# A graph network on sorted edges: first-layer messages summed by one-hot products, with the dense edge matrix built in the same pass, and counting with slots innermost

### Which function is being tuned?

```python
edge_index = jnp.stack([src, dst])
h = jnp.maximum(_layernorm(x), 0.0)
x = x + _L0_gnn_ref(h, edge_weight, ..., src, dst)      # weighted sums by dst and by src, gate
h = jnp.maximum(_layernorm(x), 0.0)
x = x + _L1_gnn_ref(h, edge_index, edge_attr_32, ...)
...
def _L1_gnn_ref(x, edge_index, edge_attr, u, batch, W1, b1, W2, b2, W3, b3, W4, b4):
    row, col = (edge_index[0], edge_index[1])
    e = jnp.concatenate([x[row], edge_attr], axis=1)
    e = jax.nn.relu(e @ W1 + b1) @ W2 + b2
    s = jax.ops.segment_sum(e, col, num_segments=x.shape[0])
    cnt = jax.ops.segment_sum(jnp.ones((e.shape[0],), e.dtype), col, num_segments=x.shape[0])
    agg = s / jnp.maximum(cnt, 1.0)[:, None]
    h = jnp.concatenate([x, agg, u[batch]], axis=1)
    return jax.nn.relu(h @ W3 + b3) @ W4 + b4
...
# L3, three times: a sum of weighted source rows, then two small products with a batch norm
    msg = x[src] * edge_atten
    agg = jax.ops.segment_sum(msg, dst, num_segments=n)
    h = agg + x
...
```

### What was edited?

- `prepare` lays its one-hot tiles out with four slots innermost (before, sixteen). The matmul by destination now makes the counts alone (49 columns instead of 196). The sum of weights by destination moves to `take_slots`, which gathers records of three words instead of two, and runs right after `prepare`.
- `edges1_windowed` takes the place of `edges1`. It multiplies the attributes with their weights into PSUM, adds the gathered rows on VectorE, takes the Relu on ScalarE, and sums by destination with a float32 product per tile: the activations times a one-hot of 96 columns, in a window that starts at a place known beforehand (16 nodes a unit, 40 of slack). Every four units VectorE adds the window to an accumulator that stays in SBUF. The product with `W2` comes once at the end, on nodes instead of edges, and writes `ends` itself, so that no scan is stored or gathered.
- The same loop builds the dense matrix that `scatter_rows` built: one node tile an iteration, 16 groups of 12 placing matmuls, each copied out by ScalarE. `scatter_rows` is gone.
- The matrix lies in DRAM by node tile and in quarters, so a chunk is read in seven pieces of 3584 bytes a partition.
- Edges outside of their window count as a reason for the general path. `prepare_general` is the `prepare` of before, for that path.

```diff
...
+WIN = 96
+SLACK = 40
+HALF_W = 3 * 16 + WIN
+RW = 3
...
-        self.at = dram("at", [NBLK + 1, CHUNKS, P, 2 * NB, CHI, CAP])
+        self.at = dram("at", [NT, CHUNKS, P, 4, CHI, CAP // 2])
...
+def prepare(c, slots, x_in, src_cols, dst_cols, ew_cols, dst_seq, dst_prev, src_rows, attr_g):
...
+            g.iota(window_i[:, :], pattern=[[16, EC // GT], [0, GT]], base=-SLACK, channel_multiplier=0)\
+                .then_inc(made, 1)
...
+            v.tensor_tensor(c.dloc[:, :], dst_i[:, :], window_i[:, :], ALU.subtract).then_inc(falls, 1)
...
+            v.tensor_scalar(fall[:, :], c.dloc[:, :], 0.0, None, ALU.is_lt).then_inc(falls, 1)
+            v.wait_ge(falls, 4)
+            v.tensor_reduce(c.fall_sum[:, 1:2], fall[:, :], AX, ALU.add).then_inc(falls, 1)
+            v.wait_ge(falls, 5)
+            v.tensor_scalar(fall[:, :], c.dloc[:, :], float(WIN - 1), None, ALU.is_gt).then_inc(falls, 1)
+            v.wait_ge(falls, 6)
+            v.tensor_reduce(c.fall_sum[:, 2:3], fall[:, :], AX, ALU.add).then_inc(falls, 1)
...
+            with v.Fori(0, ITERS) as i:
+                for k in range(2):
+                    n = i * 2 + k
+                    def of(a):
+                        return a[:, bass.ds(n * ST, ST)].rearrange("p (q e) -> p q e", e=UQ).unsqueeze(2)
+                    v.wait_ge(binned, n - 1 + LEAD)
+                    for w in range(2):
+                        v.tensor_tensor(hot[w][k][:, 0, :, :, :],
+                                        bcast(slots.values[:, 0:NT, :].unsqueeze(1), [P, TQ, NT, UQ]),
+                                        bcast(of(hi[w]), [P, TQ, NT, UQ]), ALU.is_equal).then_inc(oh_made, 1)
+                    for w in range(2):
+                        v.tensor_tensor(oh[w][k][:, :, :, :],
+                                        bcast(slots.values[:, :, :].unsqueeze(1), [P, TQ, P, UQ]),
+                                        bcast(of(lo[w]), [P, TQ, P, UQ]), ALU.is_equal).then_inc(oh_made, 1)
+                    v.wait_ge(oh_made, n * 7 + 1 + LEAD)
+                    for p in range(PARTS):
+                        v.tensor_tensor(hot[0][k][:, 1 + p, :, :, :], hot[0][k][:, 0, :, :, :],
+                                        bcast(of(parts[:, p, :]), [P, TQ, NT, UQ]), ALU.mult).then_inc(oh_made, 1)
...
+                    for t in range(ST):
+                        q, e = t // UQ, t % UQ
+                        pe.matmul(out_bins, oh[0][k][:, q, :, e], hot[0][k][:, 1:1 + PARTS, q, :, e],
+                                  start=False, stop=False, skip_group_check=True)
+                        mm = pe.matmul(in_bins, oh[1][k][:, q, :, e], hot[1][k][:, 0, q, :, e],
+                                       start=False, stop=False, skip_group_check=True)
+                    mm.then_inc(binned, 1)
...
+def take_slots(c, slots, recs):
...
+            v.tensor_copy(c.cnt[:, :], in_bins).then_inc(step, 1)
+            v.tensor_reduce(deg[:, 1, :], out_bins.rearrange("p (j n) -> p n j", j=PARTS), AX, ALU.add)\
+                .then_inc(added, 1)
...
+            v.tensor_tensor(slot_w[:, :, :], weight, slot_m[:, :, :], ALU.mult).then_inc(step, 1)
+            v.wait_ge(step, 17)
+            v.tensor_reduce(deg[:, 0, :], slot_w[:, :, :], AX, ALU.add).then_inc(step, 1)
...
+def edges1_windowed(c, slots, W1, W2):
...
+            with g.Fori(0, ITERS) as i:
+                for u in range(UN):
+                    k = u // SG
+                    super_in, slot_free = g.to_reg(i * 2 + k + 1), g.to_reg(i * 8 + u + 1 - 8 + LEAD)
+                    g.wait_ge(weights, 16 * (SG + 1))
+                    g.wait_ge(picked, super_in)
+                    g.wait_ge(summed, slot_free)
+                    for t in range(GT):
+                        col = (u % SG) * GT + t
+                        g.indirect_dma_start(rows[u][:, t, :], None, c.table[:, :],
+                                             bass.IndirectOffsetOnAxis(ap=idx[k][:, col:col + 1], axis=0))\
+                            .then_inc(gathered[u], 16)
...
+            def field(m, f, width):
+                return bcast(turn[:, f, m % 4 * UT:(m % 4 + 1) * UT].rearrange("p (q e) -> p q e", e=UQ)
+                             .unsqueeze(2), [P, UT // UQ, width, UQ])
+            def spread_codes(m, n):
+                v.wait_ge(placed, n * 4 - 4 + LEAD)
+                v.wait_ge(made, n * 5)
+                v.tensor_tensor(oh[m % 2][:, :, :, :], bcast(slots.values[:, :, :].unsqueeze(1),
+                                                            [P, UT // UQ, P, UQ]),
+                                field(m, 0, P), ALU.is_equal).then_inc(made, 1)
+                v.tensor_tensor(hot[:, :, :, :], bcast(slots.values[:, 0:2 * NT, :].unsqueeze(1),
+                                                       [P, UT // UQ, 2 * NT, UQ]),
+                                field(m, 1, 2 * NT), ALU.is_equal).then_inc(made, 1)
+            def spread_weight(m, n, p):
+                v.wait_ge(made, n * 5 + 2)
+                v.tensor_tensor(hot_w[m % 2][:, p, :, :, :], hot[:, :, :, :], field(m, 2 + p, 2 * NT), ALU.mult)\
+                    .then_inc(made, 1)
+            def flush(half, at):
+                cols = agg[:, bass.ds(at, HALF_W)]
+                v.tensor_tensor(cols, cols, ps_agg[half], ALU.add).then_inc(flushed, 1)
+            v.wait_ge(fout, 1)
+            spread_codes(0, 0)
+            for p in range(PARTS):
+                spread_weight(0, 0, p)
+            v.wait_ge(first, 3)
+            with v.Fori(0, ITERS) as i:
+                for u in range(UN):
+                    k, r, n = u // SG, u % 2, i * 8 + u + 1 + LEAD
+                    tiles = bass.ds((i * 8 + u) * GT, GT)
+                    v.wait_ge(segmented, n - 2)
+                    v.tensor_tensor(place[r][:, :, :], bcast(slots.number[:, 0:WIN].unsqueeze(1), [P, GT, WIN]),
+                                    bcast(c.dloc[:, tiles].unsqueeze(2), [P, GT, WIN]), ALU.is_equal)\
+                        .then_inc(placed_at, 1)
+                    v.wait_ge(gathered[u], i * 64 + 64)
+                    v.wait_ge(attr_in, n)
+                    v.wait_ge(acted, n - 2)
+                    v.tensor_tensor(before_relu[r], rows[u][:, :, :].rearrange("p t f -> p (t f)"), ps_z[r],
+                                    ALU.add).then_inc(summed, 1)
+                    if u % SG == SG - 1:
+                        pick(v, c, idx[k], bass.ds((i * 2 + k + 2) * ST, ST), picked)
+                    if u == 1:
+                        v.wait_ge(segmented, i * 8 + LEAD)
+                        v.wait_ge(flushed, i * 2)
+                        flush(1, i * P + F)
+                    if u == 5:
+                        v.wait_ge(segmented, i * 8 + 4 + LEAD)
+                        v.wait_ge(flushed, i * 2 + 1)
+                        flush(0, i * P + P)
+                    m = u // 2 + 1
+                    unit = i * 4 + m
+                    if u % 2 == 0:
+                        if m == 4:
+                            v.wait_ge(fout, i + 2)
+                        spread_codes(m, unit)
+                        spread_weight(m, unit, 0)
+                    else:
+                        spread_weight(m, unit, 1)
+                        spread_weight(m, unit, 2)
+            v.wait_ge(segmented, ITERS * 8 + LEAD)
+            v.wait_ge(flushed, ITERS * 2)
+            flush(1, ITERS * P + F)
+        @block.tensor
+        def _(pe):
+            for sm in (attr_in, segmented, placed):
+                pe.sem_inc(sm, LEAD)
+            pe.wait_ge(weights, 16 * (SG + 1))
+            pe.wait_ge(first, 2)
+            pe.matmul(ps_agg[1][:, 0:P], zeros[:, :], zeros[:, :], start=True, stop=True)
+            pe.matmul(ps_agg[1][:, P:HALF_W], zeros[:, :], zeros[:, 0:HALF_W - P], start=True, stop=True)\
+                .then_inc(first, 1)
+            def turn_fields(n):
+                pe.wait_ge(fcopied, n + 1)
+                pe.wait_ge(fout, n)
+                for f in range(FIELDS):
+                    for h in range(2):
+                        mm = pe.matmul(ps_turn[h * F:(h + 1) * F, f * CAP:(f + 1) * CAP], fld[:, f, :],
+                                       slots.ident[:, h * F:(h + 1) * F], start=True, stop=True)
+                mm.then_inc(fturned, 1)
+            turn_fields(0)
+            with pe.Fori(0, ITERS) as i:
+                def attr_part(u):
+                    k, r, n = u // SG, u % 2, i * 8 + u + 1 + LEAD
+                    own = slice(u % SG * FE, (u % SG + 1) * FE)
+                    pe.wait_ge(loaded[k], i * 16 + 16)
+                    pe.wait_ge(summed, n - 2)
+                    for t in range(GT):
+                        mm = pe.matmul(ps_z[r][:, t * P:(t + 1) * P], attr[k][own, t * P:(t + 1) * P], w1[own, :],
+                                       start=True, stop=True, skip_group_check=True)
+                    mm.then_inc(attr_in, 1)
+                attr_part(0)
```

(139 more changed lines are left out.)

405 lines of the change are left out of this document (312 added, 93 removed).

### What does the profiler show before the change?

One profiled execution on the slowest core, in us unless ns is written; L12 is line 12 of the kernel. 1 busy time (PEld: TensorE's weight loads), 2 busy tenths in 40 slices (PEclk: granted clock), 3 DMA queues, 4 the chain that ended last, 5 costly groups with the idle time before them and its releaser, 6 DMA issues. The chain is left out here.

```text
span 13373.6 us, 137456 instructions
## 1 busy us (share of the span) xinstructions
PE 8188.5 (61%) x39920; PEld 5186.2 (39%) x39920; DVE 6205.7 (46%) x9292; ACT 2046.2 (15%) x3450; POOL 7541.9 (56%) x6600
## 2 busy tenths in 40 slices
PE   8994444444344434443678888566666628887887
PEld 4443333333333333332444444333333317774333
DVE  5554555555555555554222222255565548883000
ACT  0000000000000000000111111122222215552000
POOL 0005888888888888887477777477777750000000
PEclk9999999999999999999798988677777759989998
DMA  9003555555555555554244444255555523337998
GB/s 405 22 0 76 91 91 92 91 92 89 92 91 91 90 90 93 91 92 76 74 106 105 105 104 106 50 144 146 147 148 146 147 64 140 140 143 308 406 405 358
DMA packets 1774960, 1787.82 MB, mean 134 GB/s; under 512 B 972712, under 2 KB 1591051, under 8 KB 1741419
## 3 DMA queue, kind: packets, MB, share of 16 engines
q1 hardware_dynamic: 781178, 1257.70, 28.0%
q0 software_dynamic: 386880, 374.80, 16.7%
q10 hardware_dynamic: 606816, 154.16, 5.1%
HBM read 1290.69 MB, written 521.85 MB: 136 GB/s over the span
## 5 line engine op out<-in xcount | busy, mean ns | idle before, releaser
L879 POOL DMA_INDIRECT acc<-edges_to_acc,edges_acc_idx x1576 | 2495.3, 1583 | 486.0 <-issue 480.2
L1035 PE MATMUL psQ<-ident,edges_v_s 128*64 128x128 f32 x1568 | 405.4, 414 | 2826.8 <-issue 2826.8
L893 POOL DMA_INDIRECT edges_rows<-node_table,edges_idx x1568 | 1636.6, 1044 | 481.0 <-issue 450.8
L1743 POOL DMA_INDIRECT edges_rows<-node_table,edges_idx x1568 | 1627.3, 1038 | 492.0 <-issue 470.5
L1345 POOL DMA_INDIRECT edges_rows<-node_table,edges_idx x1568 | 1479.5, 944 | 603.0 <-issue 467.4
L1035 PEld LDWEIGHTS psQ<-ident,edges_v_s 128*64 128x64 f32 x1568 | 210.4, 158 | 3000.7 <-issue 2972.2
L1364 DVE TENSOR_TENSOR_SCAN edges_scn<-edges_flg,edges_scn,psP 64x512 f32<-64x512 bf16 x392 | 498.5, 1272 | 1462.4 <-PE psP L1401 1462.4
L2277 PE MATMUL psP<-scatter_hot_w,scatter_oh 128*128 128x98 bf16 x9600 | 914.2, 272 | 216.3 <-DVE scatter_hot_w L2331 216.3
L953 DVE TENSOR_TENSOR edges_act_in<-edges_rows,psP 128x256 f32<-128x256 f32 x392 | 165.2, 421 | 1847.3 <-DMA edges_rows<-node_table,edges_idx 1847.3
L2423 PE MATMUL psP<-dense_chunk,h 128*64 128x448 f32 x2058 | 849.6, 568 | 202.3 <-DMA dense_chunk<-at 200.8
L2277 PEld LDWEIGHTS psP<-scatter_hot_w,scatter_oh 128*128 128x128 bf16 x9600 | 867.3, 118 | 261.5 <-issue 251.3
(11 more groups left out here) (275 smaller groups left out, 14658.0 us busy)
## 6 DMA issues: line engine op xcount, KB each, us to landing
dense_chunk<-at SPq DMA_DIRECT2D x147, 3136.0 KB, 24.3
edges_drow<-spread SPq DMA_DIRECT2D x784, 256.0 KB, 4.3
at<-scatter_stag SPq DMA_DIRECT2D x100, 1568.0 KB, 8.2
scans<-edges_outr ACTq DMA_DIRECT2D x294, 512.0 KB, 6.5
spread<-prepare_zeros SPq DMA_DIRECT2D x98, 1024.0 KB, 17.0
edges_srow<-src_rows SPq DMA_DIRECT2D x392, 256.0 KB, 3.6
edges_flg<-flags SPq DMA_DIRECT2D x784, 128.0 KB, 3.7
edges_rows<-node_table,edges_idx POOLq DMA_INDIRECT x4704
```

What stands on the lines that cost most here:

```text
L879: g.indirect_dma_start(c.acc[t][:, :], bass.IndirectOffsetOnAxis(ap=acc_idx[r][:, t:t + 1], axis=0), to_acc[r][:, t, :], None, compute_op= ...
L893: g.indirect_dma_start(rows[u][:, t, :], None, c.table[:, :], bass.IndirectOffsetOnAxis(ap=idx[k][:, col:col + 1], axis=0))\
L1035: mm = pe.transpose(ps_t[r][:, t * P:(t + 1) * P], v_s[r][:, t, :], c.ident[:, :])
L1743: g.indirect_dma_start(rows[u][:, t, :], None, c.table[:, :], bass.IndirectOffsetOnAxis(ap=idx[k][:, col:col + 1], axis=0))\
```

### How fast was the old version?

| | before |
|---|---|
| median of 3 runs | 13373.33 us (13370.53 to 13383.13) |
| the profiled execution's own time | 13375.18 us |
| its span in the trace | 13373.6 us |
| busy: PE, DVE, ACT, POOL | 8188.5, 6205.7, 2046.2, 7541.9 us |
| mean granted TensorE clock | 0.903 |
| bytes moved by DMA | 1787.82 MB, mean 134 GB/s |

### What happened to the run time?

Faster: a run takes 8.6% less time than it did.

The changed kernel takes 12221.27 us (12215.2 to 12226.92, four runs) against 13373.69 us before: a ratio of 0.9137, 95% interval 0.9121 to 0.9153, so 1152 us or 8.6% less. The profiled execution took 12221.74 us, its span is 12220.1 us.

A forecast was written before the change was run, and what follows sets the result against it. VectorE was to bound counting, TensorE's work and its wait for ScalarE the first-layer pass, DMA the dense stage. 13373 - 490 - 1141 - 50 + 35 + 390 = 12117, say 12110 us; range 11850 to 12450.

The forecast's parts named there:

- Counting: Counting stage: four slots innermost cut TensorE's matmuls to about 4 us a superblock; VectorE then bounds it, 555 us, 490 saved.
- Placing stage: Separate stage that places the dense matrix, 11015 to 12156 us: it goes entirely, 1141 us saved.
- The ends gathered no more: Gather of run ends: it goes too, about 50 us saved.
- The pass: First-layer pass: 6.0 us a unit of four gathers, 2350 us against 1958, so 390 lost.
- Float32 work: TensorE in the first-layer pass: float32 columns halve, from 4.0 us of work a unit to 2.0.
- Placing: TensorE in the first-layer pass: 24 placing matmuls a unit bring 2.8 us.
- The rest of the 6.0: First-layer pass: beyond 4.8 us of work, waiting for ScalarE's Relu (0.7 us or so) and a clock under 0.9.
- The gathers: First-layer pass: gathers at 1.25 us each pace it before; a unit's 4.8 us of TensorE work lasts as long as them.
- The dense stage: Dense stage, DMA's at share 0.92: should stay, with smaller chunk pieces costing perhaps 15 us.
- The way to a slower kernel: First-layer pass: TensorE, ScalarE and VectorE one after the other, 10 us a unit, whole 13700 us; chance of slower 0.03.

### Why was the prediction right, and where its sum was off?

The forecast was 12110 us with a range of 11850 to 12450; 12221 was measured, with the gain of 1152 us where it had been put: counting and the placing stage pay, the first-layer pass costs. Four terms were off by 43 to 70 us each, one of them on the other side, which the wide range covers.

**Main cause.** The placing of the dense matrix left its own stage and went into a pass in which TensorE had idle time. Outside it costs about 1140 us, inside 444: with the matrix built behind the passes again the kernel took 12877 us, so 655 of the 1152 us were gone, and the pass fell from 2427 to 1983 us. The windowed sum by itself changes the pass little (1983 us against 1967 with the scan). The second cause is counting, whose loop fell from about 1000 to 455 us.

**Counting, forecast 490 saved.** Some 533 were (last counting product at 1036.6 us before, at 503.6 after). That VectorE would bound it at about 5 us a superblock was right: 455/98 = 4.6 us. The reason given for TensorE's gain, the layout with four slots innermost, was only a part, so the near hit is partly luck. With sixteen innermost again, counting's loop took 584 us, not 1000: TensorE spends 1.9 ns a column in that layout, and the change cut the columns of the two matmuls from 343 to 196. The layout is worth the rest, from 584 to 455 us. The prediction read 317 ns a matmul as a price of the layout and did not divide it by the columns. The new layout with the wide product was not tried.

**Placing stage, forecast 1141 saved.** Right. The slot preparation moved ahead: from counting's last product to the first norm it took 105 us, 9 before, so the preparation costs about 96 there against 90 as a stage of its own.

**The ends gathered no more, forecast 50 saved.** Not so: from the pass's last product to the next pass's first gather it took 273 us, 18 more than before. The prediction left out the product with `W2` at the end, whose 98 matmuls take 21 us. What else replaced the time of the 49 gathers was not taken apart. The clock of the pass does not explain it: the stretch took 261 us behind a pass at 0.98, and 263 behind one at 0.59 with half of the gathers.

**The pass, forecast 390 lost.** 460 were. The unit was put at 6.0 us and took 6.2, on TensorE, as forecast: with half of the gathers left out the pass did not move (2426.7 against 2426.9 us). The parts of the 6.0 were off both ways, so that it came this near is partly luck.

- Float32 work was put at 2.0 us a unit and took 3.46. This is the step that was mis-sized most. The 2.0 was half of what the scan's pass needed at a granted clock of 0.89; the new pass had 0.59. At 0.98, with TensorE's idle time filled by products that nobody reads, the same work took 2.21 us, and the kernel, with more to do, 12101 us.
- Placing was put at 2.8 us and took 2.38. The 117 ns a matmul behind the 2.8 is the whole placing stage over its matmuls, 1141/9725, idle time included; busy time is 922/9725 = 95 ns.
- The rest of the 6.0, 1.2 us of waiting, was 0.6. All of TensorE's pauses stand ahead of the sum by destination, until ScalarE's Relu is done: 214 in the pass, 0.3 to 1.9 us each but for one of 5.6. A third of this time (73 of 229 us) falls on the one unit in eight whose Relu stands behind ScalarE's issuing of two stores of the matrix (1.0 us).

Why the clock was low is shown in part. Filling the pauses brought it to 0.98, but the filling is also work, and the two were not separated. More idle time does not always mean a lower clock: the scan's pass had 0.89 with TensorE idle for a fifth of it, this one 0.59 with a tenth. The page "TensorE: Matmul & The Clock Gate" of the Trainium skill describes in its section "A second HAM failure mode: psum-queue depth-cycling" a kernel in which short idle moments between groups of matmuls make the clock go back and forth between its two levels. This trace goes back and forth as well: the eight float32 matmuls of an attribute product take 1.15 us at 7005 us from the span's start and 2.07 us at 7013.

**The gathers, forecast 5.0 us a unit.** Wrong, and hidden behind TensorE. With float32 sums made bf16, TensorE was busy for 1801 us instead of 2199 and the pass fell by only 151 us, to 2276: the gathers now took 1144 ns each, 5.8 us a unit with their issue. With VectorE's bf16 products left out as well they took 963 ns and the pass 1994 us. The prediction carried a duration over from a pass in which VectorE was busy for 503 of 1958 us to one where it has 1417 of 2430. The Trainium skill, page "SBUF — State Buffer", section "Who interferes with whom", says that a VectorE instruction with two SBUF inputs contends with a GpSimd instruction that reads SBUF; the two runs agree. It infers there that making descriptors for a transfer is not touched by a `tensor_tensor` of VectorE. Here GpSimd's gathers are slowed by it, and the measurement decides; whether their descriptors or the reading of their index tile is held up, no run separates.

**The dense stage, forecast 15 lost.** 65 were. The cause is the new layout of the matrix, in which a chunk is read in seven pieces of 3584 bytes a partition instead of one: with the old layout put back (and the placing stage with it) the stage took 1136 us from first to last product, with the new 1202, and over the stage with the output the DMA rate fell from 393 to 375 GB/s. SyncE also needs 5.0 us to issue such a read instead of 0.3. Whether the short pieces or their places in DRAM cost it was not tried apart. The stage had a DMA share of 0.92 before, so a slower transfer was not hidden.

**Chances.** The way to a slower kernel, with the engines of a unit one after the other (10 us a unit), did not come: pauses of TensorE are 0.6 us of the 6.2.

### What carries over to other kernels?

Work moved into a stage where an engine has idle time is paid by that stage's next bound, and each engine's duration has to be read at the load and the clock that the merged stage will have: here 444 us were paid for 1140 saved, and 5.8 us of gathers lay right under 6.2 of TensorE, so that removing TensorE's work alone gained little. Look at the granted clock before counting the columns of float32 matmuls; here five products a unit that nobody reads, put where TensorE waited, made the kernel 120 us faster. Check a clock of 1.00 against the duration of a matmul whose time at both levels is known, since a stretch without records also prints 1.00. Divide a matmul's time by its columns before you put it down to its layout, and divide busy time, not stage time, by the number of matmuls.

### What did the runs show of the hardware?

- A printed clock of 1.00 can mean that the trace has no clock record. In the kernel before, none stands ahead of 6374 us, and the zeroth pass is printed at 1.00; its float32 matmuls of 128 columns take 422 ns in the median, as in the changed kernel at a recorded 0.50 (421), and not 276 as in the first-layer pass before, at 0.89. The zeroth pass takes as long in both kernels (5068 and 5057 us from its first gather to its last).
- Placing matmuls of 98 bf16 columns take 2.36 to 2.40 us for 24 at either level, 0.50 or 0.98; only the float32 ones (1.15 against 2.07 us for an attribute product, 1.03 to 1.10 against 2.02 for a sum) follow the clock. What of a matmul is bound to the clock has to be read at both.
- With sixteen slots innermost, a stride of 32 bytes, counting's matmuls of 49, 147 and 196 columns took 281, 455 and 543 ns, 1.8 ns for each further column. With four innermost, a stride of 8 bytes, those of 49 and 147 took 230 and 318 ns, 0.9 ns a column. The clock of the first kind has no record.
- A gather by GpSimd takes 944 ns by itself and up to 1.99 us while VectorE works on bf16 tiles with both inputs in SBUF. VectorE's float32 one-hot, also with both inputs in SBUF but of 384 elements, costs little (955 ns in the mean in the pass without the matrix, and up to 1.33 us), and for gathers that run beside its float32 add alone, with one operand in PSUM, the traces show 944 ns as without it.
